# Attention times V with 129-column products for three of four query tiles, and TensorE adding the low part's sums

## The edit

Before, each high part of the probabilities was multiplied by the 65 columns (V high and ones) and by the 64 columns of V low in two products, both added up in the same 64 columns of PSUM. For three of the four query tiles one product of 129 columns is made now, and the low part's sums stay in 64 columns of their own (3 x 129 + 65 = 452 of the bank's 512 columns); the fourth tile is done as before. The division writes both halves, `o_norm` and `o_low`, in three products. The turning is made of matmuls with the identity in f32, `o_norm` and `o_low` added up in PSUM, in place of transposes. The slice of `o_low` for the fourth tile is zero.

```diff
+DIVIDE_STEPS = 4
...
+        o_low = sb("o_low", [P, QT, DH], F32)
...
-        acc4 = acc[:, 0:QT * (DH + 1)].rearrange("p (n c) -> p n c", n=QT)
+        acc_hi = [acc[:, qt * VW:qt * VW + DH + 1] for qt in range(QT)]
+        sums = acc[:, 0:(QT - 1) * VW].rearrange("p (n c) -> p n c", n=QT - 1)
...
             def p_times_v(step):
                 g = step // STEPS
                 if step % STEPS == 0 and g > 0:
-                    pe.wait_ge(fin_step, 2 * g)
+                    pe.wait_ge(fin_step, DIVIDE_STEPS * g)
...
                         hi = prob_hi[:, at, qt * P:(qt + 1) * P]
-                        pe.matmul(acc4[:, qt, :], hi, V[:, off:off + DH + 1], start=t == 0 and qt == 0,
+                        if qt < QT - 1:
+                            pe.matmul(sums[:, qt, :], hi, V[:, off:off + VW], start=t == 0 and qt == 0,
+                                      stop=False, skip_group_check=True)
+                            continue
+                        pe.matmul(acc_hi[qt], hi, V[:, off:off + DH + 1], start=False,
                                   stop=False, skip_group_check=True)
-                        pe.matmul(acc4[:, qt, 0:DH], hi, V[:, off + DH + 1:off + VW], start=False, stop=False,
+                        pe.matmul(acc_hi[qt][:, 0:DH], hi, V[:, off + DH + 1:off + VW], start=False, stop=False,
                                   skip_group_check=True)
                     for qt in range(QT):
-                        m = pe.matmul(acc4[:, qt, :], prob_lo[:, at, qt * P:(qt + 1) * P], V[:, off:off + DH + 1],
+                        m = pe.matmul(acc_hi[qt], prob_lo[:, at, qt * P:(qt + 1) * P], V[:, off:off + DH + 1],
                                       start=False, stop=True, skip_group_check=True)
...
             def turn_heads(g):
                 pe.wait_ge(bank_free, USE["OT", g])
-                pe.wait_ge(fin_step, (g + 1) * 2)
+                pe.wait_ge(fin_step, (g + 1) * DIVIDE_STEPS)
+                if g == 0:
+                    pe.wait_ge(low_ready, 1)
                 for k in range(QT // 2):
-                    m = pe.transpose(bank[:, k * P:(k + 1) * P],
-                                     o_norm[:, 2 * k:2 * k + 2, :].rearrange("p a d -> p (a d)"), ident[:, :])
+                    for part in (o_norm, o_low):
+                        m = pe.matmul(bank[:, k * P:(k + 1) * P],
+                                      part[:, 2 * k:2 * k + 2, :].rearrange("p a d -> p (a d)"), ident[:, :],
+                                      start=part is o_norm, stop=part is o_low)
                 m.then_inc(bank_ready, 1)
...
+            dve.memset(o_low[:, QT - 1, :], 0.0).then_inc(low_ready, 1)
...
             def divide(g):
                 dve.wait_ge(pv_done, (g + 1) * STEPS)
-                dve.reciprocal(rden[:, :], acc4[:, :, DH]).then_inc(fin_step, 1)
-                dve.wait_ge(fin_step, g * 2 + 1)
-                dve.tensor_tensor(o_norm[:, :, :], acc4[:, :, 0:DH],
-                                  rden[:, :].rearrange("p (n a) -> p n a", a=1).broadcast_to([P, QT, DH]),
+                root = rden[:, :].rearrange("p (n a) -> p n a", a=1)
+                dve.reciprocal(rden[:, :], acc[:, DH:DH + (QT - 1) * VW + 1:VW]).then_inc(fin_step, 1)
+                dve.wait_ge(fin_step, g * DIVIDE_STEPS + 1)
+                dve.tensor_tensor(o_norm[:, 0:QT - 1, :], sums[:, :, 0:DH], root[:, 0:QT - 1, :].broadcast_to(
+                    [P, QT - 1, DH]), ALU.mult).then_inc(fin_step, 1)
+                dve.tensor_tensor(o_norm[:, QT - 1, :], acc_hi[QT - 1][:, 0:DH], root[:, QT - 1, :].broadcast_to([P, DH]),
                                   ALU.mult).then_inc(fin_step, 1)
+                dve.tensor_tensor(o_low[:, 0:QT - 1, :], sums[:, :, DH + 1:VW], root[:, 0:QT - 1, :].broadcast_to(
+                    [P, QT - 1, DH]), ALU.mult).then_inc(fin_step, 1)
```

More of the change, by code:

```diff
@@ L248, in build @@
         tail_ready = sem("tail_ready")
+        low_ready = sem("low_ready")
         w_hi = sem("w_hi")
@@ L797, in _ @@
             pe.wait_ge(xn2_kept, 4)
-            pe.wait_ge(fin_step, 2 * GROUPS_OF_QUERIES)
+            pe.wait_ge(fin_step, DIVIDE_STEPS * GROUPS_OF_QUERIES)
             gate(1, 0, acc[:, :])
```

## The program it belongs to

```python
xn = layernorm(x)                                   # x: 1 x 1024 x 128
q = (xn @ Wq).reshape(1, 1024, 8, 64)
k = (ctx @ Wk).reshape(1, 6404, 8, 64)              # ctx: 1 x 6404 x 96
v = (ctx @ Wv).reshape(1, 6404, 8, 64)
attn = softmax(einsum('bihd,bjhd->bhij', q, k) / 8)
x = x + einsum('bhij,bjhd->bihd', attn, v).reshape(1, 1024, 512) @ Wo + bo
...
# then, on layernorm(x), one step of a gated cell: sigmoid, sigmoid, tanh,
# c = f*c0 + i*g, h = tanh(xt @ wo.T + c @ uo.T + b), and x = x + h
```

## The kernel as it stood

| what | value |
|---|---|
| time, median of 3 runs (lowest, highest) | 945.9 us (940.65, 946.97) |
| the profiled execution: time, span | 938.82 us, 937.0 us |
| granted TensorE clock, mean | 0.989 |
| busy TensorE / GpSimd / ScalarE / VectorE | 883.5 / 828.5 / 722.9 / 600.8 us |
| high part of the probabilities times V, 65 columns (L664) | 3264 products |
| the same, 64 columns (L666) | 3264 products |
| low part of the probabilities times V, 65 columns (L669) | 3264 products |
| chain that ended last, by engine | TensorE 76%, GpSimd 8%, VectorE 7%, ScalarE 6% |

### Profiler output for the unedited kernel

The page is one execution under the profiler, slowest core; times in us unless marked ns, Lnnn a source line. Parts: engine busy times, 40 slices in busy tenths (PEclk is TensorE's granted clock), DMA queues, the critical chain, the costliest instruction groups (busy, mean ns, idle before and its releaser), DMA issues.

```text
span 937.0 us, 31286 instructions
## 1 busy us (share of the span) xinstructions
PE 883.5 (94%) x14304; PEld 531.7 (57%) x14335; DVE 600.8 (64%) x634; ACT 722.9 (77%) x813; POOL 828.5 (88%) x467
## 2 busy tenths in 40 slices
PE   6788999999999999999999999999999999999984
PEld 3333655656566656666566666666565666666551
DVE  4776766676666667676766667666766667673414
ACT  5788877787887778787887878787777877787853
POOL 6698988999899988999899989998999988999980
PEclk8999999999999999999999999999999999999997
DMA  8000000000000000000000000000000000000000
GB/s 205 1 1 2 2 2 2 2 2 2 3 2 2 2 2 2 2 2 3 1 3 2 2 2 2 2 3 2 2 2 2 2 2 2 25 3 2 2 1 23
DMA packets 8012, 7.86 MB, mean 8 GB/s; under 512 B 1416, under 2 KB 6792, under 8 KB 7880
## 3 DMA queue, kind: packets, MB, share of 16 engines
q1 hardware_dynamic: 7448, 4.67, 2.0%
q10 hardware_dynamic: 432, 1.18, 0.4%
HBM read 5.33 MB, written 0.52 MB: 6 GB/s over the span
## 4 chain that ended last, share of the span: by engine, by line
PE 76%; POOL 8%; DVE 7%; ACT 6%; issue 1%; DMA 1%; ACTq 0%; DVEq 0%; POOLq 0%
PE sc L629 23%; PE accs L664 11%; PE mx L508 10%; PE accs L666 9%; PE accs L669 9%; POOL prob_lo L430 8%; DVE part_max L1086 4%; PE sc L650 4%; ACT V L855 2%; PE accs L492 2%; ACT sc L922 2%; ACT prob L862 1%; PE accs L496 1%; PE accs L494 1%; ACT shift L914 1%
## 5 line engine op out<-in xcount | busy, mean ns | idle before, releaser
L430 POOL TENSOR_TENSOR prob_lo<-prob 128x1024 bf16<-128x1024 f32 (+1 forms) x416 | 763.3, 1863 | 63.3 <-ACT prob L903 60.1
L1086 DVE TENSOR_REDUCE part_max<-mx 128x1 f32<-128x1024 f32 x363 | 443.7, 1222 | 226.3 <-PE mx L508 225.9
L903 ACT ACTIVATE prob<-sc 128x1024 f32<-128x1024 f32 (+1 forms) x416 | 397.9, 1006 | 130.3 <-PE sc L650 129.9
L664 PE MATMUL accs<-V,prob 128*128 128x65 bf16 x3264 | 306.1, 193 | 7.6 <-POOL prob_lo L430 5.2
L666 PE MATMUL accs<-V,prob 128*128 128x64 bf16 x3264 | 304.2, 194 | 0.0
L664 PEld LDWEIGHTS accs<-V,prob 128*128 128x128 bf16 x3264 | 228.1, 98 | 63.4 <-issue 37.7
L629 PE MATMUL sc<-q_hi,K 64*128 64x512 bf16 x1632 | 248.8, 378 | 8.2 <-ACT sc L922 8.2
L666 PEld LDWEIGHTS accs<-V,prob 128*128 128x128 bf16 x3264 | 232.2, 97 | 0.0
L669 PE MATMUL accs<-V,prob_lo 128*128 128x65 bf16 x3264 | 231.3, 193 | 0.0
L922 ACT CAST sc<-shift 128x1024 f32<-128x1024 bf16 (+1 forms) x207 | 203.6, 984 | 6.6
L629 PE MATMUL sc<-q_lo,K 64*128 64x512 bf16 x816 | 158.3, 377 | 0.0
(11 more groups left out here) (230 smaller groups left out, 501.0 us busy)
## 6 DMA issues: line engine op xcount, KB each, us to landing
V<-in_ctx_dram ACTq DMA_DIRECT2D x3, 384.0 KB, 6.5
V<-in_ctx_dram SPq DMA_DIRECT2D x3, 384.0 KB, 8.3
V<-in_x_dram SPq DMA_DIRECT2D x2, 256.0 KB, 7.3
K<-in_L_xattn_Wo_dram SPq DMA_DIRECT2D x2, 256.0 KB, 9.5
ctx_lo<-in_x_dram SPq DMA_DIRECT2D x1, 512.0 KB, 4.1
V<-in_L_xattn_Wq_dram SPq DMA_DIRECT2D x1, 256.0 KB, 7.6
out_dram<-xnT_lo SPq DMA_DIRECT2D x1, 256.0 KB, 2.3
out_dram<-V SPq DMA_DIRECT2D x1, 256.0 KB, 2.3
```

The source lines that it names most:

```text
L430: pool.tensor_tensor(prob_lo[:, s, :], prob[:, s, :], prob_hi[:, s, :], ALU.subtract).then_inc(lo_pool, 1)
L664: pe.matmul(acc4[:, qt, :], hi, V[:, off:off + DH + 1], start=t == 0 and qt == 0, stop=False, skip_group_check=True)
L903: act.activation(prob[:, slots(step), :], sc[step % 2][:, 0:len(tiles_of(step)), :], ACT.Exp, scale=SCALE).then_inc(p_ready, 1)
L1086: return dve.tensor_reduce(part_max[:, qts[0], piece:piece + 1], b[:, :, :], AX.XY, ALU.max)
```

## Measured

Slower: a run takes 0.55% more time than it did.

| | before | after |
|---|---|---|
| median of 17 runs each (lowest, highest), us | 942.43 (937.98, 947.17) | 947.81 (944.05, 952.93) |
| ratio to before, 95% interval | | 1.0055 [1.0032, 1.0077] |
| span of the profiled execution, us | 937.0 | 944.9 |
| busy TensorE / GpSimd, us | 883.5 / 828.5 | 885.0 / 828.5 |

A forecast was written before the change was run, and what follows sets the result against it. TensorE was taken to bound the kernel where the change acts, GpSimd right behind. 946 us, less 8.5 gain, plus 10 group-end cost, gave about 947 us, 8 times in 10 between 935 and 957.

The forecast's parts named there:

- The gain: Products with V: 3.5 ns of each product is not columns; three saved per key tile, 816 tiles, 8.6 us, 8 to 9 showing.
- The forecast's way to the other side: 129-column products save 7 ns per pair (17 us), and slack after the group ends swallows half the cost: 935 us.
- GpSimd as a cap: Blocks with extra products: the TensorE gain is capped at some 0.5 us per two blocks; some falls where GpSimd sets pace.
- The division: At each of 16 group ends: three products in place of one, 0.95 us for 0.42, 0.5 us more, on the path.
- The turning: At each group end: four f32 products for two transposes, about 1 us against some 0.35 us, 0.6 us more.
- The slack: Between TensorE and GpSimd at group ends: takes about 0.4 of 1.1 us per group; 0.6 x 16, some 10 us, stays.

## Review

### Why the prediction came out in size, and which step of it was off

The main cause of the slowdown: at the end of each of the 16 groups TensorE turns the heads' outputs by four f32 products in place of two transposes, 1.09 us in place of 0.37 us, and this stands on the path whole. With the wide products in place, putting these four products in costs 12.0 us (944.8 us against 932.8; 11.2 us by the ratios to before, 10.4 us by GpSimd's idle time), more than the 8.8 us that the wide products bring. The division in three products adds 3 to 4 us more. The kernels with one or both of the two costs taken out leave V's low part out of three query tiles' results; they serve to time the parts.

**The gain: as forecast.** The forecast was that each product with V carries about 3.5 ns that are not columns, that one such share is saved in each of 3 x 816 places (8.6 us), and that 8 to 9 us of it show. The pace fell from 0.365 to 0.353 us per tile in the rows read, 12 ns or 4 ns per product left out (15 ns, or 5, by the medians of the whole trace: 10 to 12 us in all), and with the wide products alone the kernel took 932.8 us, ratio 0.9907 [0.9877, 0.9937], 8.8 us less. The forecast's way to the other side, 7 ns per pair and 17 us, did not happen: a 129-column product does not hide its whole start. The Trainium skill, page "TensorE: Matmul & The Clock Gate", section "Wait — 56ns, not 53.3ns?", puts a fixed 2.5 ns on each matmul at the full clock; this trace shows 4 to 5 ns saved for each product that was merged away, at a granted clock of 0.99, so the measured figure is what counts here.

**GpSimd as a cap: right, and reached in part.** The forecast was that some of the gain falls where GpSimd sets the pace. In a block pair with a key product GpSimd is busy 7.45 us of 8.02, and the saving of 0.09 us is far below the 0.57 us of room: it shows whole. In the last eight steps of every second group GpSimd already worked back to back (14.00 us), and over the last twelve steps 0.17 us was saved in place of 0.28. GpSimd's idle time fell from 63.3 to 54.8 us with the wide products alone, 8.5 us of the 10 to 12 that the pace gives.

**The division: right mechanism, too dear.** The forecast said three products would take 0.53 us more than one. They overlap, each starting 0.08 us before its predecessor has ended, and take 0.34 us more; TensorE's wait grew from 0.45 us to 0.78 us, and the stretch in which GpSimd does the first eight steps of a group became 0.33 us longer. With the three products and the transposes the kernel took 937.2 us, 4.4 us over the wide products alone.

**The turning: too cheap.** The forecast was 0.6 us more per group; it is 1.09 - 0.37 = 0.72 us.

**The slack: this step failed.** The forecast let slack between TensorE and GpSimd take 0.4 us of the 1.1 us in each group. There was none. In these blocks TensorE set the pace already: with the wide products alone GpSimd had 14.90 us of work in the 15.42 us of the eight steps at a group's start, and idled for the rest. GpSimd waits there for the exponential of the scores, and in TensorE's own order the next scores come after the products with V, which wait for the division, and after the turning. So a delay of TensorE reaches GpSimd with the next scores. The eight steps became 0.33 us longer by the division, 0.71 us by the turning and 1.04 us by both, against 0.34, 0.72 and 1.06 us added on the engines. Both costs put into the kernel before, with its narrow products, took 16.5 us more (959.2 us against 942.7, ratio 1.0183 [1.0148, 1.0217]), 1.03 us per group. So the cost was forecast at 10 us, and beside the wide products it was 14 to 15 us (the changed kernel at ratio 1.0055 against 0.9907, 947.8 us against 932.8).

**A slip in the sum.** 1.1 us less 0.4 us of slack is 0.7 us and not 0.6; 16 groups make it 11 us, and the forecast total 948 to 949 us.

**The total was near by luck.** The forecast of 947 us stood on a base of 946 us, the median of three runs; in the larger sample the kernel before took 942.4 us. The forecast was 1.5 us more, the measured change 5.2 us. Three misses met: a base 3.5 us too high, a division 0.19 us per group too dear (3 us), and a turning and a slack that made the cost some 8 us too small.

**What stays open.** Gain and costs measured apart add up to -8.8 + 17.3 = +8.5 us by the ratios and -9.9 + 16.5 = +6.6 us by the medians, where the whole change is +5.2 us [3.0, 7.3]. By GpSimd's idle time they add up to -8.5 + 15.2 = +6.7 us, and the change shows +6.8 us. So nothing points to an effect of the one on the other, but the times alone cannot exclude one of 3 us. No run tried another way to add the low sums, on VectorE for instance.

### What to carry to other kernels

When products are merged to save their fixed shares (here 4 to 5 ns each, 2448 times, of which 8.8 us showed), price first what the separated sums need at the end: here 16 group ends at about 1 us each took it all back. The low sums kept apart were here a second tile to turn, and an addition "for free" in PSUM cost two f32 products of 0.22 us each per group besides the loss of the cheaper transposes. Two busy engines are no proof of slack between them: compare the work of each with the length of the block. The one whose work is shorter than the block waits (here GpSimd, 14.90 us of 15.42), and a delay of the other comes through whole.

### What the runs showed of the hardware

- An f32 product of 128 columns with the identity occupies TensorE 0.22 us (407.61, 407.83, 408.06, 408.28 in the changed kernel's weight loads); its record appears twice, a transpose's once: 64 matmul records for 32 products of `o_norm`, 32 for 32 transposes. Two transposes and the change to the next bf16 product take 0.37 us, two products 0.64 us, four 1.09 us. The Trainium skill, page "Perfetto Trace Analysis", section "Transposes", advises to make logical transposes as transposes and not as standard matmuls; this case agrees, with 4.3 us for 32 of them.
- VectorE's three products out of PSUM, with no wait between them, overlap: 128x192, 128x64 and 128x192 f32, 0.36 + 0.21 + 0.35 = 0.92 us one by one, took 0.76 us, each starting 0.08 us before the one ahead of it had ended.
- A 129-column product takes about 57 ns of TensorE between 65-column products: 353 ns for a tile, less six narrow products at 365 / 12 = 30.4 ns, leaves 171 ns for three. 129 columns at the full 2.4 GHz are 54 ns (the granted clock was 0.99).
